# Moving the experts' layer norm into attention's tail, gating by token group, and deferring the routing steps

**Profile.** The page is one execution under the profiler, slowest core; times in us unless marked ns, Lnnn a source line. Parts: engine busy times, 40 slices in busy tenths (PEclk is TensorE's granted clock), DMA queues, the critical chain, the costliest instruction groups (busy, mean ns, idle before and its releaser), DMA issues.

```text
span 745.3 us, 13333 instructions
## 1 busy us (share of the span) xinstructions
PE 632.1 (85%) x4880; PEld 564.5 (76%) x4880; DVE 487.7 (65%) x1258; ACT 372.4 (50%) x857; POOL 281.4 (38%) x293
## 2 busy tenths in 40 slices
PE   2429989799899646749999999798999999999994
PEld 1428866569898532347888888698999999999993
DVE  3367869675612787575778774388478677787762
ACT  0026887783432548355665543342156556565541
POOL 2534334354300505023422334101244666566533
PEclk9858999999999956669999999689999999999998
DMA  7910000206000390300000002103176767778843
GB/s 207 214 46 4 2 2 1 96 1 191 1 1 1 88 203 1 116 1 5 3 5 4 6 4 85 48 1 117 17 255 186 249 186 250 228 194 260 186 110 68
DMA packets 30412, 67.89 MB, mean 91 GB/s; under 512 B 6890, under 2 KB 20755, under 8 KB 28011
## 3 DMA queue, kind: packets, MB, share of 16 engines
q0 software_dynamic: 13200, 48.20, 22.3%
q1 hardware_dynamic: 17147, 18.84, 9.4%
HBM read 60.90 MB, written 6.61 MB: 91 GB/s over the span
## 4 chain that ended last, share of the span: by engine, by line
PE 47%; DVE 6%; ACT 2%; issue 2%; POOL 1%; POOLq 0%; DVEq 0%; ACTq 0%
PE bank L1861 10%; PE bank L1821 4%; PE bank L1824 4%; PE bank L1825 4%; PE bank L1823 4%; PE bank L1822 4%; PE bank L1741 3%; PE bank L1677 2%; PE bank L1720 2%; DVE amx L2434 1%; PE bank L1697 1%; PE bank L1727 1%; PE bank L1639 1%; PE bank L1703 1%; DVE big L2440 1%
## 5 line engine op out<-in xcount | busy, mean ns | idle before, releaser
L2509 DVE TENSOR_SCALAR big<-bank 128x256 f32<-128x256 f32 (+1 forms) x126 | 52.1, 414 | 54.7 <-PE bank L1825 54.5
L1274 ACT ACTIVATE big<-bank 128x256 f32<-128x256 f32 (+1 forms) x126 | 47.6, 379 | 49.6 <-PE bank L1825 49.6
L798 POOL TENSOR_TENSOR big<-big,arc 128x423 f32<-128x423 f32 (+1 forms) x48 | 37.8, 814 | 77.3 <-DVE arc L2454 77.3
L825 POOL DMA_INDIRECT total<-big,goal x32 | 53.6, 1674 | 24.5 <-issue 17.8
L1821 PE MATMUL bank<-x_lead,w_lead 128*128 128x256 f32 x192 | 56.5, 294 | 0.3 <-issue 0.3
L1824 PE MATMUL bank<-x_both,w_lead 128*128 128x256 f32 x192 | 54.5, 284 | 0.0
L1825 PE MATMUL bank<-x_both,w_rest 128*128 128x256 f32 x192 | 54.2, 282 | 0.0
L1823 PE MATMUL bank<-x_lead,w_rest 128*128 128x256 f32 x192 | 54.1, 282 | 0.0
L1822 PE MATMUL bank<-x_rest,w_lead 128*128 128x256 f32 x192 | 54.1, 282 | 0.0
L2520 DVE SCALAR_TENSOR_TENSOR big<-big 128x256 f32<-128x256 f32 (+1 forms) x126 | 50.3, 410 | 0.0
L832 POOL DMA_INDIRECT big<-x_rows,origin x32 | 33.3, 1042 | 41.1 <-DVE goal L2566 23.2
(11 more groups left out here) (530 smaller groups left out, 1993.2 us busy)
## 6 DMA issues: line engine op xcount, KB each, us to landing
big<-in_patches SPq DMA_DIRECT2D x1, 1536.0 KB, 7.4
areg<-in_e_gate_up SPq DMA_DIRECT2D x1, 1536.0 KB, 6.5
shared_lead<-in_e_gate_up POOLq DMA_DIRECT2D x1, 1536.0 KB, 6.7
wreg<-in_ffn_w SPq DMA_DIRECT2D x1, 1152.0 KB
ffw_lead<-in_ffn_w POOLq DMA_DIRECT2D x1, 1152.0 KB, 6.6
out<-total SPq DMA_DIRECT2D x2, 423.0 KB
wreg<-in_in_w SPq DMA_DIRECT2D x2, 419.0 KB, 9.2
wreg<-in_in_w SPq DMA_DIRECT2D x4, 209.5 KB, 10.1
```

The source lines that it names most:

```text
L825: pool.indirect_dma_start(out=total, in_=YS[:, j % 2, q * D:(q + 1) * D], in_offset=None, out_offset=bass.IndirectOffsetOnAxis(ap=goal[:, ...
L1274: nc.scalar.activation(GS[:, n % 3, 0:w], bank[2 * (n % 2)][:, 0:w], ACT.Silu).then_inc(S["g_silu"], 1)
L2509: v.tensor_scalar(UM[:, n % 3, 0:w], bank[2 * (n % 2) + 1][:, 0:w], 10.0, -10.0, ALU.min, ALU.max).then_inc(S["u_clip"], 1)
```

**Starting point.**

- time, median of 3 runs: 744.89 us (743.32 to 749.29)
- the profiled execution's own time: 747.13 us
- its span: 745.3 us
- TensorE matmul busy: 632.1 us (85%)
- VectorE busy: 487.7 us (65%)
- ScalarE busy: 372.4 us (50%)
- GpSimd busy: 281.4 us (38%)
- granted TensorE clock, mean of the span: 0.92

**Computes.**

```python
h = h + _L1_attn_ref(_layernorm(h), w_q, w_k, w_v, w_o, b_o)
h = h + _L1_ffn_ref(_layernorm(h), ids, gate_w, gate_bias, w1, w2, w3, w1s, w2s, w3s)

def _expert(xf, W1, W2, W3):          # 192 -> 768 -> 192
    gate = jnp.minimum(xf @ W1, 10.0)
    up = jnp.clip(xf @ W3, -10.0, 10.0)
    return jax.nn.silu(gate) * up @ W2

scores = jnp.sqrt(jax.nn.softplus(flat @ gate_w))         # 8 experts
_, indices = jax.lax.top_k(scores + gate_bias, 2)
weights = jnp.take_along_axis(scores, indices, axis=1)
weights = weights / jnp.clip(weights.sum(axis=-1, keepdims=True), 1e-06)
y = _expert(flat, w1s, w2s, w3s)                          # shared, all tokens
# + for each token the two chosen experts' outputs, times their weights
```

**Change tried.**

- The norm of token tiles 0 to 5 is done in two groups of three within attention's last batch. Their transposes stand before and between the last output projections, and the third group (tiles 6 to 8) is normalised after them.
- The gate's matmuls are done by group: two groups (24 matmuls) before the first shared item, the third (12) ahead of block 2. The third group is turned ahead of block 1.
- ScalarE's Exp of the gate moves from ahead of the first block to block 2, its Sqrt from block 2 to block 6.
- VectorE's routing steps stand two or three blocks later, the placing of slots is four blocks later (after block 24 for 20).

```diff
-        LN_BANK = {2: ((4, 5), (6, 7), (2, 3))}
+        LN_BANK = {2: ((4, 5), (6, 7), (2, 3)), 3: ((4, 5), (0, 1), (6, 7))}
...
-        PLACED = FIRST - 2
+        PLACED = 4 * KH
...
+            def moe_tokens(g):
+
+                act.wait_ge(ln_turned, 3 * 3 + g + 1)
+                a, b = [bank[n] for n in ln_bank(3, g)]
+                nc.scalar.copy(XTa[:, g * CM:(g + 1) * CM], a[:, 0:CM]).then_inc(ln_out, 1)
+                nc.scalar.copy(XTb[0:DB, g * CM:(g + 1) * CM], b[0:DB, 0:CM]).then_inc(ln_out, 1)
...
+                if i == NB:
+                    for g in range(2):
+                        deviations(g, ln_var, 3 * TT + 3 * (g + 1), ln_std)
...
-            ln(3)
...
+            moe_tokens(0)
+            moe_tokens(1)
+            act.wait_ge(ln_out, LN_BASE[3] + 4)
             lead_x(0)
-            act.wait_ge(ln_out, LN_BASE[4])
             lead_x(1)
-            act.wait_ge(S["g_dve"], 1)
-            nc.scalar.activation(ge[:, :], gn[:, :], ACT.Exp).then_inc(S["g_act"], 1)
+            deviations(2, ln_var, 4 * TT, ln_std)
...
+                    if n == 2:
+                        act.wait_ge(S["g_dve"], 1)
+                        nc.scalar.activation(ge[:, :], gn[:, :], ACT.Exp).then_inc(S["g_act"], 1)
                     nc.scalar.activation(GS[:, n % 3, 0:w], bank[2 * (n % 2)][:, 0:w], ACT.Silu).then_inc(S["g_silu"], 1)
-                    if n == 2:
+                    if n == 0:
+                        moe_tokens(2)
+                    if n == KH:
                         act.wait_ge(S["g_dve"], 2)
                         nc.scalar.activation(gs[:, :], gs[:, :], ACT.Sqrt).then_inc(S["g_act"], 1)
...
+                if g == 1:
+                    act.wait_ge(ln_out, LN_BASE[4])
...
+            turn(3, X, (0,))
+            pe.wait_ge(S["h_att"], 7)
+            turn(3, X, (1,))
             out_project(7)
             out_project(8)
 
-
-            turn(3, X)
-            pe.wait_ge(ln_out, LN_BASE[4])
-            pe.wait_ge(S["ld_small"], 96)
-            for t in range(TT):
-                mm(bank[4][:, t * NE:(t + 1) * NE], XTa[:, t * P:(t + 1) * P], gatew[:, 0, :], start=t == 0, stop=False, skip_group_check=True)
-            for t in range(TT):
-                last = mm(bank[4][:, t * NE:(t + 1) * NE], XTb[0:DB, t * P:(t + 1) * P], gatew[0:DB, 1, :],
-                          start=False, stop=True, skip_group_check=True)
-            last.then_inc(S["g_mm"], 1)
+            def gate(g):
+
+                pe.wait_ge(ln_out, LN_BASE[3] + 2 * (g + 1))
+                if g == 0:
+                    pe.wait_ge(S["ld_small"], 96)
+                for t in range(3 * g, 3 * (g + 1)):
+                    o = bank[4][:, t * NE:(t + 1) * NE]
+                    mm(o, XTa[:, t * P:(t + 1) * P], gatew[:, 0, :], start=t == 0, stop=False, skip_group_check=True)
+                    last = mm(o, XTb[0:DB, t * P:(t + 1) * P], gatew[0:DB, 1, :], start=False, stop=True, skip_group_check=True)
+                if g == 2:
+                    last.then_inc(S["g_mm"], 1)
+
+            gate(0)
+            gate(1)
...
+                    if n == 1:
+                        turn(3, X, (2,))
+                    if n == 2:
+                        gate(2)
+                    if n == KH + 4:
...
-                    if n == PLACED * KH + 2:
+                    if n == PLACED:
...
+                if i >= 7:
+                    out_stats(2 * (i - 7))
+                    out_stats(2 * (i - 7) + 1)
                 if i >= 6:
...
-            for t in range(6):
-                out_stats(t)
-            for t in range(6, TT):
-                out_added(t)
-                out_stats(t)
-            dve.wait_ge(S["h_att"], TT)
+            def aggregate(g):
+
+                for t in range(3 * g, 3 * (g + 1)):
+                    v.bn_aggr(mv[:, t, :], stats[:, t, :]).then_inc(ln_var, 1)
+
+            def moe_normal(g):
+
+                w = slice(3 * g, 3 * (g + 1))
+                dve.wait_ge(ln_var, 3 * TT + 3 * (g + 1))
+                dve.wait_ge(ln_std, STD_BASE[3] + g + 1)
+                st.add(v.reciprocal(rstd[:, w], std[:, w]))
+                st.wait()
+                for t in range(3 * g, 3 * (g + 1)):
+                    v.tensor_scalar(X[:, t, :], H[:, t, :], mv[:, t, 0:1], rstd[:, t:t + 1], ALU.subtract, ALU.mult).then_inc(ln_x, 1)
+
+            out_stats(4)
+            out_stats(5)
+            st.wait()
+            aggregate(0)
+            aggregate(1)
+            moe_normal(0)
+            out_added(6)
+            out_stats(6)
+            moe_normal(1)
...
-            ln(3)
+            def shared_out(g):
+
+                c, k = ITEMS[g][1], SHARED[ITEMS[g][1]]
+                dve.wait_ge(S["e_mm"], halves(g + 1))
+                h = H[:, GCH * c:GCH * c + k, :]
+                v.tensor_tensor(h, h, bank[4 + g % 2][:, 0:k * D].rearrange("p (k d) -> p k d", d=D), ALU.add).then_inc(S["s_acc"], 1)
+
+            def step(n):
+
+                g, m = divmod(n, KH)
+                if m == 0 and g:
+                    product(g - 1, KH - 1)
+                    if g >= 2:
+                        rest_x(g)
+                        if ITEMS[g - 2][0] == "shared":
+                            shared_out(g - 2)
+                clip(g, m)
+                if m:
+                    product(g, m - 1)
...
+            out_added(7)
+            out_stats(7)
             rest_x(0)
+            out_added(8)
+            out_stats(8)
+            st.wait()
+            aggregate(2)
             rest_x(1)
+            moe_normal(2)
+            step(0)
+            step(1)
             dve.wait_ge(S["g_mm"], 1)
...
+            step(2)
             dve.wait_ge(S["g_act"], 1)
...
-            clip(0, 0)
+            step(3)
...
-            clip(0, 3)
-            product(0, 2)
+            step(7)
...
-            product(0, 5)
-
-            clip(1, 0)
...
-            product(1, 5)
+            step(15)
...
-            for g in range(2, len(ITEMS)):
-                for m in range(KH):
-                    clip(g, m)
-                    if m:
-                        product(g, m - 1)
-                    if g == 2:
-                        spread_step(m)
-                    if g == PLACED and m == 4:
-                        slot_meta()
-                product(g, KH - 1)
-                if g + 1 < len(ITEMS):
-                    rest_x(g + 1)
-                if ITEMS[g - 1][0] == "shared":
-                    shared_out(g - 1)
+            for n in range(16, STEPS):
+                step(n)
+                if 0 <= n - 17 < 6:
+                    spread_step(n - 17)
+                if n == PLACED:
+                    slot_meta()
+            product(len(ITEMS) - 1, KH - 1)
```

More of the change, by code:

```diff
@@ L1296, in turn @@
                     pe.wait_ge(ln_x, k * TT + 3 * (g + 1))
-                    if g == 2 and k != 2:
+                    if g == 2 and k < 2:
                         pe.wait_ge(ln_out, LN_BASE[k] + LN_OUT[k])
@@ L1812, in up @@
                         pe.wait_ge(S["u_clip"], n - 1)
-                    if n == KH + 2:
+                    if n == 1:
[3 more added lines that the diff above has]
+                    if n == KH + 4:
                         pe.wait_ge(S["picked"], 1)
@@ L2618, in _ @@
                 st.wait()
-            clip(0, 1)
+            step(4)
             st.add(v.scalar_tensor_tensor(out=p, in0=p, scalar=1.0, in1=s, op0=ALU.add, op1=ALU.mult))
@@ L2624, in _ @@
             v.scalar_tensor_tensor(out=s, in0=gv[:, :], scalar=0.0, in1=p, op0=ALU.max, op1=ALU.add).then_inc(S["g_dve"], 1)
-            product(0, 0)
-            clip(0, 2)
-            product(0, 1)
+            step(5)
+            step(6)
             dve.wait_ge(S["g_act"], 2)
@@ L2639, in _ @@
                 st.add(v.max_index(topi[:, t, :], top[:, t, :], gr[:, t, :]))
-            clip(0, 4)
-            product(0, 3)
+            step(8)
             st.wait()
@@ L2647, in _ @@
             st.add(v.tensor_tensor(M2[:, :, :], it3, topf[:, :, 1:2].to_broadcast([P, TT, NE]), ALU.is_equal))
-            clip(0, 5)
-            product(0, 4)
+            step(9)
             st.wait()
@@ L2662, in _ @@
             st.add(v.tensor_scalar(csum[:, :], csum[:, :], 1e-6, None, ALU.max))
-            clip(1, 1)
-            product(1, 0)
+            step(10)
             st.wait()
@@ L2672, in _ @@
             st.add(v.tensor_reduce(weight[:, 0:TT], pk[:, :, :], AX.X, ALU.add))
-            clip(1, 2)
-            product(1, 1)
+            step(11)
             st.wait()
@@ L2683, in _ @@
             st.add(v.tensor_copy(tot[:, :, :], et(bank[7][:, RT:2 * RT])))
-            clip(1, 3)
-            product(1, 2)
+            step(12)
             st.wait()
@@ L2693, in _ @@
             st.add(v.tensor_tensor(slot[:, :, :], slot[:, :, :], et(bank[7][:, 0:RT]), ALU.add))
-            clip(1, 4)
-            product(1, 3)
+            step(13)
```

(3 more changed lines are left out.)

**Forecast.** TensorE was taken to bound this stretch, with VectorE pacing the first blocks. Gains of 12.5 and 1.4 us less 2, 1 and 0.5 gave about 10.5, so 744.9 became 734.4; predicted 734.0 us, range 729 to 740.

**Outcome.** Slower: a run takes 0.8% more time than it did.

The changed kernel takes 751.53 us (median of 12 runs, 746.42 to 754.38 without one disturbed run), the kernel before 745.44 us in the same sessions: ratio 1.008, 95% interval 1.0052 to 1.0108. It is 0.8% slower.

What follows compares the result with a forecast made beforehand.

Steps and rivals of the forecast that it cites:

- Block 0 starts 12.5 us sooner: Between attention and experts: early norm and transposes remove TensorE's long wait, so block 0 begins near 474 instead of 486.6 us.
- The clock stays at 2.4 GHz: Between attention and experts: with no long TensorE wait, the granted clock was expected not to fall to 1.2 GHz.
- Blocks 0 to 12 lose about 3 us to the moved work and win 1.4 from the clock: First blocks: third group's transposes and gate cost 2 us, Exp 1 us; clock recovery in blocks 0 to 2 returns 1.4.
- The 1 us charged for the Exp: First blocks, ScalarE: Exp now stands among silus, with table switches, charged as a loss of 1 us.
- The gather loses half a microsecond: Ahead of the routed items: placing four blocks later uses most of the gather's 9 us slack, charged 0.5 us.
- The routed items keep what is gained: Routed items behind the gather: TensorE-bound, so they were to keep the time gained ahead of them; no separate size.
- The way to a slower kernel that was named: Gather becomes last wait, holding routed items; VectorE's stretch grows, clock falls: about 748 us; slower by over 1% given 0.03.

**Why the prediction was wrong.**

Forecast was 734.0 us (729 to 740), 1.5% faster, from a sum of gains that came to about 734.4; measured was 751.53 us, 0.8% slower.

**The main cause.** The change moved VectorE's first normalising operations (`tensor_scalar`, SBUF to SBUF, 128x192 fp32) into the 7.45 us in which GpSimd subtracts the shared expert's weights. Three of them then took 3.53 us instead of 0.97, TensorE waited 3.3 us in all for the norm, as long as before the change, and its clock fell. With nothing but the subtractions moved behind the norm, the changed kernel took 744.18 us for 751.53 (ratios to the kernel before 0.9986 and 1.008). The same overlap put into the kernel before, with nothing else changed, took it from 745.75 to 751.38 us (ratio 1.0083): nine such operations took 6.98 us instead of 2.70. The Trainium skill, "SBUF — State Buffer", section "Who interferes with whom", says that `tensor_scalar` in a 2-port mode and a GpSimd instruction exclude each other, and that the one which came first holds the shared port pair for its whole length. The traces agree on VectorE's side: its operations went at about GpSimd's pace, 1.2 us each, and while it subtracted each of them ended 0.11 to 0.13 us after one of its instructions, and the aggregation (0.71 us for nine, in both cases) was not slowed. GpSimd was not held back by them in turn: its six took 7.45 us beside them and 7.41 us before the change. These runs show that VectorE's operations had to wait for GpSimd's; that the shared port is the reason rests on the Trainium skill.

The same overlap was put in or taken out in three kernels, and it was worth 7.4 us in the changed kernel, 5.6 us in the one with the norm's part alone (747.15 to 741.57 us) and 5.6 us in the kernel before. It is the larger cause, not the only one: the wait for the picks, below, was worth 5.3 us by itself. The two do not add up (9.6 us with the placing one block earlier as well), the clock fell at other places in each trace, and the intervals of the two single repairs overlap.

**Block 0 starts 12.5 us sooner: failed.** It started 6.7 us sooner, measured from the same attention matmul. With the subtractions moved 4.4 of the missing 5.8 us came back: 3.2 because the last projections start at 22.2 us after that point, not 25.4, and the rest because the clock did not fall over them. The forecast took the norm's duration from rows in which GpSimd was idle, and never asked what GpSimd did at the new place. With that repaired block 0 started 11.1 us sooner, so the mechanism was right and its size nearly so. Two smaller misses are in the rest. The two statistics put ahead of a batch's sums delay the attention chain by 0.5 us. And the 24 gate matmuls took 3.7 us, not 2.7: the forecast halved the time that they took at half clock, but in the order of the change a matmul took 0.16 us at full clock and 0.26 at half, where in the old order, all 128-row ones first, it had taken 0.22 at half.

**The clock stays at 2.4 GHz: failed.** It fell to 1.2 GHz three times in this stretch of the changed kernel, for 13.7 us in all, against one stretch of 17.1 us before. The falls came behind the waits of 2.3 and 1.0 us for the norm and around the 2.1 us wait for the picks, one at the start of the blocks. With the subtractions moved it stayed at full speed from 466 to 535 us in the quickest of ten executions, with the picks' wait still there: a wait of about 2 us did not always lower it. It then fell behind a wait of 1.1 us for the gathered rows (0.76 over 534 to 541 us). With the counting matmuls and the placing moved as well it fell at the start of the blocks (0.74 over 6.5 us) although the norm was quick. So moving the subtractions does not by itself keep the clock up, and what decides it is not settled by these runs.

**Blocks 0 to 12 lose about 3 us to the moved work and win 1.4 from the clock: a wait was missing from this term.** They took 30.9 us against 23.1, 7.8 more where the forecast had 1.6. The forecast missed a wait that the diff shows: the counting matmuls moved by two blocks, from block 8 to 10, but VectorE's picks (the two experts of each token), for which they wait, moved from behind its step for block 5 to behind that for block 9. Of three blocks' distance one was left, and TensorE waited 2.1 us and ran at half clock around and behind it (0.56 of full speed over 6 us). With the counting matmuls alone moved behind block 11 these blocks took 26.1 us, and the time was 746.19 us, 5.3 us less. Even so they are 3 us longer than before the change. In both traces the mean clock over them was about the same (0.93 and 0.94), so the 3 us charged for the moved work were near, and the 1.4 us from the clock did not come. The third group's transposes and gate among them and the Exp between two silus can be read in the trace as parts of the 3 us, though no run took either out alone: TensorE waits 1.4 us at block 4, and in ScalarE's row both table switches are seen.

```profile
483.99 1.28 ACT L1285 ACT_TABLE_LOAD   x1 [2.49 <-DVE creg L2677]
485.28 0.27 ACT L1285 ACTIVATE creg<-creg 128x72 f32<-128x72 f32 x1
485.57 1.28 ACT L1286 ACT_TABLE_LOAD   x1
486.86 0.66 ACT L1286 ACTIVATE big<-bank 128x256 f32<-128x256 f32 x2
```

The Trainium skill, "ScalarE: Activation LUTs", section "What ACT_TABLE_LOAD costs", gives about 1283 ns for the load itself; the rows agree with 1.28 us. The 1 us charged for the Exp stands against that wait of 1.4 us.

**The gather loses half a microsecond: mis-sized.** Placing four blocks later used up all of the 9 us of slack; TensorE waited 1.4 us for the gathered rows, and blocks 12 to 30 took 40.3 us instead of 38.2. Placing one block earlier, with the other two repairs, took that wait away but put 1.0 us of waiting ahead of the placing, and these blocks took 40.1 us.

**The routed items keep what is gained: right.** From block 30 to the end the traces show 197.5 us before and 198.2 after, and 197.1 to 197.8 us in the six other kernels. Nearly all of the difference was made ahead of that block.

**The way to a slower kernel that was named** was a late gather with a longer VectorE stretch. The stretch did grow and the clock did fall, but the gather's 1.4 us was among the smallest of the waits, and the largest part of the loss came from an engine whose work beside the norm the forecast did not mention.

**Which part of the change is worth having.** The norm in groups alone gave nothing while the port conflict stood (747.15 us, ratio 1.0004) and 0.35% with the subtractions behind it (741.57 us, 0.9965, interval 0.9939 to 0.9991). The whole change with three repairs gave about the same (741.92 us, 0.9959). In the traces these last two differ: with the whole change and three repairs block 0 starts 11.1 us sooner than before and block 30 6.3 us sooner, with the norm alone 4.3 and 3.3 us. The medians do not show that difference, and the first trace is of the quickest of ten executions (738.21 us). Whether starting block 0 ahead of the third group gains or loses by itself is not settled.

**What to carry to other kernels.**

Before VectorE work is moved to another time, look at GpSimd's timeline at the new place: a duration read where GpSimd was idle does not hold where it computes on SBUF. When a producer and its consumer on two engines are both shifted "two blocks later", count the distance between them before and after on each engine; the late one sets the wait. And try the cheap repair first: one wait on the engine that is off the critical path was worth 5.6 to 7.4 us, more than the best form of the change gained over the kernel before (4.2 us).

**What the runs showed of the hardware.**

- Beside a row of GpSimd `tensor_tensor` instructions of 128x512 (1.24 us each) VectorE's `tensor_scalar` of 128x192 from SBUF to SBUF took up to 1.3 us, against 0.37 us alone. One ended behind each GpSimd instruction, and GpSimd's row was hardly longer (7.45 us for 7.41).
- The gate's matmuls with 8 columns, in the changed order, took 0.16 us each at the full clock and 0.26 us at half (3.15 us for twelve): halving the clock did not double them. At half clock the order mattered: 0.22 us each with all of one shape first.
- The same 2.1 us wait of TensorE went with a slow clock in one trace (0.56 of full speed from 497 to 503 us, the wait's end included) and not in another (1.00). A wait of 1.4 us for gathered rows left it at 1.00, one of 1.1 us in another trace was followed by a fall (0.76 over 7 us).
